# Softmax row sums of an attention layer: the last three key blocks added on VectorE, one accumulator for each query tile

### What does this kernel compute?

```python
x = x + 0.5 * ffn(layernorm(x))
...
q = concat([q_C, rope(q_R)])           # 16 heads, 128 + 64 wide, from a latent of 64
k = concat([k_C, rope(k_R)])
scores = clip(einsum('bhqd,bhkd->bhqk', q, k), -80.0, 80.0)
scores = where(causal, scores, -inf)
weights = softmax(scores / sqrt(192), axis=-1)
attn = einsum('bhqk,bhkd->bhqd', weights, v)
x = x + attn @ W_O.T
...
x = x + 0.5 * ffn(layernorm(x))
```

### What does the change do?

All steps of the second query tile but its first (4) are now added into an accumulator, and each query tile has an accumulator of its own. The ones-matmuls of steps 9, 10 and 11 are gone. The first add of an accumulator now waits for the sum of the same accumulator in the pair before. The rest of the order of each engine is as it was.

```diff
--- before.py
+++ after.py
@@ -49,14 +49,14 @@
 NS = len(STEPS)
 WARM = 16
 NPB = 6
-ACC = (range(KB), range(KB, 2 * KB + 1))
+ACC = (range(KB), range(KB, NS))
 NA = sum(len(steps) - 1 for steps in ACC)
 NG = NS // 2
 UNIT_AT = {0: 0, 1: 1, 3: 2, 5: 3}
-SUMS_BEFORE = {2: ["acc0"], 5: ["acc1", 9]}
+SUMS_BEFORE = {2: ["acc0"]}
 SUMS_AFTER = {1: ["first"]}
-SUMS_NEXT = [10, 11]
-SUM_ORDER = ["first", "acc0", "acc1", 9, 10, 11]
+SUMS_NEXT = ["acc1"]
+SUM_ORDER = ["first", "acc0", "acc1"]
 SCALE = 1.0 / float(np.sqrt(np.float32(DH + DR)))
 CLIP = 80.0
 CLIP_LO, CLIP_HI = float(np.exp(-CLIP * SCALE)), float(np.exp(CLIP * SCALE))
@@ -136,7 +136,7 @@
             [("uq", [P, H, DL], F32), ("uk", [P, H, DL], F32), ("uv", [P, H, DL], F32), ("wo", [P, H, D], F32),
              ("qr", [P, H, DR], F32), ("qs", [P, NP, P], F32)],
             [("pr", [P, NPB, 2, HALF], F32),
-             ("p_acc", [P, 2, HALF], F32),
+             ("p_acc", [P, 2, 2, HALF], F32),
              ("zT", [P, HALF // BT, BT], F32),
              ("rzb", [P, HALF // BT, BT], F32)])
         wr = sb("wr", [P, NC, E_RT])
@@ -535,8 +535,8 @@
 
                 def sums(p, k):
 
-                    first, last = k in ("first", "acc1"), k in ("acc0", NS - 1)
-                    q0, w = {"first": (0, P), "acc0": (P, HALF - P), "acc1": (0, HALF)}.get(k) or columns(k)
+                    first, last = k in ("first", "acc1"), k in ("acc0", "acc1")
+                    q0, w = {"first": (0, P), "acc0": (P, HALF - P), "acc1": (0, HALF)}[k]
                     if first and (p > 0 or k == "acc1"):
                         pe.wait_ge(zT_ready, 2 * p + (k == "acc1"))
                     if k == "first":
@@ -546,10 +546,7 @@
                     if k == "acc1":
                         pe.wait_ge(acc_done, NA * (p + 1))
                     for h in range(2):
-                        if k in ("acc0", "acc1"):
-                            v = p_acc[:, h, q0:q0 + w]
-                        else:
-                            v = pr[:, (0 if k == "first" else NS * p + k) % NPB, h, 0:w]
+                        v = pr[:, NS * p % NPB, h, 0:w] if k == "first" else p_acc[:, k == "acc1", h, q0:q0 + w]
                         ins = nc.tensor.matmul(ps[2][h * DL:(h + 1) * DL, 1, q0:q0 + w], ones[:], v, start=first,
                                                stop=last, skip_group_check=True)
                     ins.then_inc(sum_done, 1)
@@ -740,13 +737,10 @@
                     sc.wait_ge(scores_done, g + 1)
                     if g >= NPB:
                         p, s = divmod(g - NPB, NS)
-                        if s in ACC[0] or s in ACC[1]:
-                            sc.wait_ge(pv_done, g - NPB + 1)
-                            sc.wait_ge(acc_done, accumulated(p, s))
-                            if s == 0:
-                                sc.wait_ge(sum_done, summed(p, "first"))
-                        else:
-                            sc.wait_ge(sum_done, summed(p, s))
+                        sc.wait_ge(pv_done, g - NPB + 1)
+                        sc.wait_ge(acc_done, accumulated(p, s))
+                        if s == 0:
+                            sc.wait_ge(sum_done, summed(p, "first"))
                     w = columns(g % NS)[1]
                     nc.scalar.activation(pr[:, g % NPB, :, 0:w], ps[g % 2][:, :, 0:w], ACT.Exp, scale=SCALE
                                          ).then_inc(exp_done, 1)
@@ -1019,13 +1013,14 @@
                     ve.wait_ge(clip_done, g + 1)
                     q0, w = columns(s)
                     v = pr[:, g % NPB, :, 0:w]
-                    to = p_acc[:, :, q0:q0 + w]
+                    to = p_acc[:, STEPS[s][0], :, q0:q0 + w]
                     if s == 1:
                         if p > 0:
-                            ve.wait_ge(sum_done, summed(p - 1, "acc1"))
+                            ve.wait_ge(sum_done, summed(p - 1, "acc0"))
                         nc.vector.tensor_tensor(to, pr[:, (g - 1) % NPB, :, P:HALF], v, ALU.add).then_inc(acc_done, 1)
                     elif s == KB + 1:
-                        ve.wait_ge(sum_done, summed(p, "acc0"))
+                        if p > 0:
+                            ve.wait_ge(sum_done, summed(p - 1, "acc1"))
                         nc.vector.tensor_tensor(to, pr[:, (g - 1) % NPB, :, :], v, ALU.add).then_inc(acc_done, 1)
                     else:
                         ve.wait_ge(acc_done, accumulated(p, s) - 1)
@@ -1034,7 +1029,7 @@
                 def turn(z):
 
                     p, qt = divmod(z, 2)
-                    ve.wait_ge(sum_done, summed(p, "acc0" if qt == 0 else NS - 1))
+                    ve.wait_ge(sum_done, summed(p, "acc0" if qt == 0 else "acc1"))
                     nc.vector.transpose(zT[:].rearrange("p a b -> p (a b)"), ps[2][:, 1, :]).then_inc(zT_ready, 1)
 
                 def invert(z):
@@ -1100,8 +1095,10 @@
                         turn(2 * p)
                         if more:
                             rotate_low(p + 1, 1)
+                    if i >= 4:
+                        accumulate_rows(2 * k)
+                        accumulate_rows(2 * k + 1)
                     if i == 4:
-                        accumulate_rows(2 * k)
                         invert(2 * p)
                         if more:
                             rotate(p + 1, 2)
```

### Where does the old version spend its time?

The page is one execution under the profiler, slowest core; times in us unless marked ns, Lnnn a source line. Parts: engine busy times, 40 slices in busy tenths (PEclk is TensorE's granted clock), DMA queues, the critical chain, the costliest instruction groups (busy, mean ns, idle before and its releaser), DMA issues.

```text
span 547.3 us, 8452 instructions
## 1 busy us (share of the span) xinstructions
PE 514.2 (94%) x2988; PEld 392.9 (72%) x2988; DVE 451.4 (82%) x955; ACT 219.5 (40%) x339; POOL 104.7 (19%) x98
## 2 busy tenths in 40 slices
PE   5589999998888999999999999999999889999995
PEld 5378999997565666666666665656588679999995
DVE  6668898988857698989899998989744668898986
ACT  2353444443245544443534343544300453444441
POOL 4563443510023000000000000000070013434410
PEclk9698999999897999999999999999999998999999
DMA  7911011000000000000000000000030001111002
GB/s 257 417 49 44 36 56 57 1 2 1 0 1 0 2 0 1 1 1 1 0 1 1 1 1 0 2 1 1 29 125 1 1 3 56 38 56 40 0 2 78
DMA packets 9249, 18.67 MB, mean 34 GB/s; under 512 B 1280, under 2 KB 3328, under 8 KB 9088
## 3 DMA queue, kind: packets, MB, share of 16 engines
q1 hardware_dynamic: 8928, 18.22, 9.8%
q10 hardware_dynamic: 288, 0.02, 0.0%
HBM read 17.20 MB, written 1.05 MB: 33 GB/s over the span
## 4 chain that ended last, share of the span: by engine, by line
PE 87%; DVE 9%; ACT 2%; issue 1%; DMA 1%; POOL 0%; SPq 0%; DVEq 0%
PE ps L227 20%; PE ps L228 18%; PE ps L229 18%; PE ps L531 12%; PE ps L637 5%; PE ps L553 5%; PE ps L503 3%; DVE x L903 2%; PE ps L506 1%; PE ps L406 1%; PE ps L364 1%; DVE xT_lo L852 1%; PE ps L373 1%; DVE m_lo L909 1%; PE ps L472 1%
## 5 line engine op out<-in xcount | busy, mean ns | idle before, releaser
L751 ACT ACTIVATE pr<-ps 128x1024 f32<-128x1024 f32 (+1 forms) x96 | 77.5, 813 | 114.6 <-PE ps L229 113.9
L903 DVE SCALAR_TENSOR_TENSOR x<-ps,g_now,x 128x256 f32<-128x256 f32 x256 | 105.9, 475 | 17.1 <-PE ps L229 16.9
L300 POOL TENSOR_TENSOR w_hi<-w_raw,ones 128x512 fp32r<-128x512 f32 x36 | 38.7, 1074 | 360.6 <-DMA w_raw<-in_ffn 231.5
L227 PE MATMUL ps<-w_hi,m_hi 128*128 128x256 f32 x288 | 82.6, 287 | 6.4 <-DVE m_lo L909 6.4
L229 PE MATMUL ps<-w_hi,m_lo 128*128 128x256 f32 x288 | 82.5, 287 | 0.0
L228 PE MATMUL ps<-w_lo,m_hi 128*128 128x256 f32 x288 | 82.5, 287 | 0.0
L531 PE MATMUL ps<-pr,vv 128*64 128x512 f32 (+3 forms) x384 | 72.2, 497 | 0.0
L680 ACT CAST m_hi<-mm 128x512 fp32r<-128x512 f32 x72 | 44.8, 622 | 60.9 <-PE ps L229 60.7
L674 ACT ACTIVATE mm<-ps 128x512 f32<-128x512 f32 x72 | 43.1, 599 | 58.8 <-PE ps L229 55.7
L227 PEld LDWEIGHTS ps<-w_hi,m_hi 128*128 128x128 f32 x288 | 55.9, 194 | 10.4 <-DVE m_lo L909 5.2
L909 DVE TENSOR_TENSOR m_lo<-mm,m_hi 128x512 fp32r<-128x512 f32 x72 | 62.1, 865 | 0.9
(11 more groups left out here) (125 smaller groups left out, 889.4 us busy)
## 6 DMA issues: line engine op xcount, KB each, us to landing
w_raw<-in_ffn SPq DMA_DIRECT2D x36, 256.0 KB, 2.6
wo<-in_wo SPq DMA_DIRECT2D x1, 2048.0 KB, 13.7
x<-in_x SPq DMA_DIRECT2D x8, 128.0 KB, 2.8
out<-x SPq DMA_DIRECT2D x8, 128.0 KB, 1.9
uq<-in_uq SPq DMA_DIRECT2D x1, 512.0 KB, 6.0
uk<-in_uk SPq DMA_DIRECT2D x1, 512.0 KB, 6.8
qr<-in_qr SPq DMA_DIRECT2D x1, 512.0 KB, 7.7
qs<-in_qs SPq DMA_DIRECT2D x1, 512.0 KB, 8.5
```

The source lines that it names most:

```text
L227: nc.tensor.matmul(o, ah, bh, start=start, stop=False, skip_group_check=True)
L300: nc.gpsimd.tensor_tensor(w_hi[:, slot, :], w_raw[:, slot, :], ones[:, 0:1].to_broadcast([P, EW]), ALU.mult).then_inc(w_cut[f], 1)
L751: nc.scalar.activation(pr[:, g % NPB, :, 0:w], ps[g % 2][:, :, 0:w], ACT.Exp, scale=SCALE).then_inc(exp_done, 1)
L903: nc.vector.scalar_tensor_tensor(out=x[:, t, :], in0=unit_out(m, b), scalar=0.5 if j is None else g_now[:, t, j:j + 1], in1=x[:, t, :], op ...
```

### How long did it take before?

| what | value |
|---|---|
| time, median of 3 runs (lowest to highest) | 545.32 us (545.12 to 546.63) |
| profiled execution: its time / its span | 549.03 us / 547.3 us |
| TensorE busy over the span | 514.2 us (94%) |
| VectorE busy over the span | 451.4 us (82%) |
| ScalarE busy over the span | 219.5 us (40%) |
| GpSimd busy over the span | 104.7 us (19%) |
| all adds of line 1032 into `p_acc`, 40 of them | 38.1 us |
| chain of work that ended last, share by engine | PE 87%, DVE 9%, ACT 2% |

### What did the forecast say?

TensorE paced the loop at 28.8 us a pair; VectorE would pace it after the change. Six middle pairs near +1.2, second pair -1.4, first and last -1.3, tail +0.8: net near -0.7, 544.7 us, range 541 to 549.

### Did it help?

Run time went up by 1.3%.

| | before | changed |
|---|---|---|
| time, median (lowest to highest) | 545.35 us (545.12 to 546.63) | 553.89 us (548.34 to 554.09) |
| ratio, 95% interval | | 1.013 (1.0075 to 1.0186) |
| profiled execution: time / span / mean granted clock | 549.03 / 547.3 us / 0.974 | 548.34 / 546.5 us / 0.987 |
| a middle pair of heads | 28.73 us | 29.13 us |

The change made the kernel slower, by 8.5 us at the median. The two profiled executions do not show it: that of the changed kernel was its fastest, at a mean granted TensorE clock of 0.987, while four other executions of it had 0.972 to 0.975 and took 553.4 to 554.1 us. So the totals of the two traces must not be subtracted; stretches at the same clock can be.

A forecast was written before the change was run, and what follows sets the result against it.

The forecast's parts named there:

- VectorE becomes the pacing engine: Loop over head pairs: VectorE's need rises from 26.64 to near 29.1 us a pair, TensorE's falls to 27.4.
- 28.9 if gaps closed: Loop over head pairs: VectorE's need per pair if some small gaps between its dependent operations close, instead of 29.1 us.
- the term +0.1 to +0.3 a pair: Six middle pairs of heads: each gets 0.1 to 0.3 us longer, together near +1.2 us.
- One pair gives back TensorE's 1.4 us: Second pair, VectorE busy for only 24.70 of 30.80 us: the 1.4 us taken from TensorE are gained.
- The first and the last pair gain 1.3 us, less 0.8 for the tail: Loop's ends: perhaps 1.3 us gained as VectorE rotates fewer queries, 0.8 lost as the last sum awaits two adds.
- TensorE's idle time has a price of its own: Loop over head pairs: TensorE's 1.4 us were to become idle time waiting for clipped probabilities; no clock cost was counted.
- The way to a slower kernel: Middle pairs: VectorE's gaps stay, TensorE's idle time feeds back, 0.7 us more each, 548.5 us; slower by over 0.3%: 0.26.

The follow-up runs named there:

- the second trace: The changed kernel profiled again with nothing edited, against the kernel before: 553.14 us against 545.40, ratio 1.0149.

### Why was the prediction wrong?

The prediction said 544.7 us, range 541 to 549; the kernel took 553.9. It was right that VectorE would become the pacing engine. The step that failed is the end of the loop: the last pair of heads was to gain, and it lost 2.3 to 4.2 us.

**The main cause.** The change takes 1.4 us of sums from TensorE and puts 2.0 us of adds on VectorE, which had only 2.1 us of idle time in a pair of 28.73. VectorE then paces the loop. A pair takes 29.13 us, and TensorE waits for it. With the adds of steps 10 and 11 put back on TensorE a pair took 28.07 us and the kernel 541.8 us, 0.6% faster than before; with all adds kept and 1.0 us of other work taken from VectorE, a pair took 28.13 us and the kernel 544.0 us against 546.1. On top of the slower pairs, 2.4 us in six of them, the last pair costs 2.3 to 4.2 us more than before: TensorE's new pause at its start is followed by a lower clock, and the output projection starts later.

**VectorE becomes the pacing engine: right.** The prediction read from VectorE's timeline that it would need 29.1 us a pair, and a pair took 29.13. Its other figure, 28.9 if gaps closed, and the use of 28.8 for a pair of 28.73 made the term +0.1 to +0.3 a pair; it was +0.40, so six middle pairs cost 2.4 us and not 1.2.

**One pair gives back TensorE's 1.4 us: half right.** The prediction read this from a pair in which VectorE was busy for only 24.70 of 30.80 us and called it the second; it is the first of the eight. It went from 30.95 to 29.5 us. But the kernel with two accumulators and no fewer sums took 30.12 us there, and at the same clock of 0.96 for this pair the changed kernel's first trace has 29.47. So about 0.65 us are shown to come from the sums; the rest of the 1.4 can be the lower clock of this pair in the trace before, 0.94.

**The first and the last pair gain 1.3 us, less 0.8 for the tail: wrong, and this was the step that failed.** For the first pair the gain was counted a second time, since the pair above is the first: with it the sum has nine pairs, and the kernel has eight. The reason given, that VectorE rotates fewer queries there, holds for the last pair alone. This part of the slip can't be more than 1.3 us, and 544.7 + 1.3 would still be 546.0. The rest is the last pair. From its first add to the first residual add it went from 24.89 us to 27.14 in one trace and 29.04 in the other. The 4.15 us of the second trace have three parts:

- At its start, 1.14 us (0.92 in the first trace). The pair has no queries to project for a next one, so TensorE runs out of work and waits 2.03 us for VectorE's clip. A window behind it shows clock 0.69, and matmuls of 512 columns at 0.42 us each in place of 0.23. With idle matmuls added on TensorE the pause was 0.72 us, the clock stayed at 1.00, and this part was 0.3 us shorter than before the change.
- At its end, 1.33 us in both traces. The adds of steps 10 and 11 stand in VectorE's queue ahead of the scaling that the output projection waits for. The prediction saw only that the last sum waits for them, and took 0.8. Besides, the adds and the scaling took longer than elsewhere, 1.86 and 1.75 us in place of 1.21 and 0.68.
- In the output projection, 1.68 us in one trace and none in the other: the clock fell to 0.68 behind the pause at the end.

With the idle matmuls the whole last pair took 25.0 us in two traces, 0.1 more than before. So even at full clock it gave no gain worth counting.

**TensorE's idle time has a price of its own: not in the sum.** The prediction gave TensorE's 1.4 us a value of zero once VectorE paces. They are worth less than zero where they gather into one pause. In the second trace of the changed kernel the stretches of lower clock at 376 to 384 and 400 to 408 us come to 3.4 us of full clock missing, nearly all of it in the last pair; the kernel before had none in its last pair. Laid beside the kernel with two accumulators alone, which took 545.7 us and so stands for the kernel before, that trace is 7.8 us longer: 2.4 in six middle pairs, 4.15 in the last one, 1.5 behind it at a lower clock, and -0.26 up to the end of the first pair. The Trainium skill, TensorE: Matmul & The Clock Gate, "What's actually happening", has the clock fall when the array has been idle. The pause ahead of the last pair agrees in both traces; the pause at the end agrees in one (0.68) and not in the other, where the clock stayed at 1.00. What sets this apart stays open, and so do the 1.5 us: lower clock ahead of the loop and in the second feed-forward moves from execution to execution in both kernels. The nine executions of the changed kernel have a median clock of 0.975, those of the kernel before 0.984.

**The way to a slower kernel.** The prediction's strongest way to a slower kernel was a feedback of 0.7 us into each middle pair, 548.5 us (544.7 + 6 x 0.7 would be 548.9). No such feedback shows: middle pairs took the same 29.13 us in both traces, 0.4 more than before, with VectorE idle for 0.64 of 29.10 us, near the 0.5 that the prediction let stand. More than half of the extra time lay outside the middle pairs.

### What carries over to other kernels?

Before moving work to an engine, add its new need up from start-to-start times and compare it with the other engine's need after the change, piece by piece: here one add of three was worth 0.6% and the next two cost more than they saved. Look at the first and the last round of the loop by themselves, since the work that keeps an engine fed in the middle may be missing there, and an engine's order decides what a new operation delays. Idle time on TensorE isn't free when it gathers into a pause of some microseconds: here one of 2.03 us. Compare traces stretch by stretch, each with its own granted clock, since two with the same mean can have the low clock in different places.

### What did the runs show of the hardware?

A pause of 2.03 us ahead of the last pair was followed by a granted clock of 0.68 and 0.69 in the two traces of the changed kernel, while the pause at the end of the loop (1.34 us ahead of the last sum, 0.50 ahead of the projection) was followed by 0.68 in one execution and 1.00 in another.

VectorE's adds of 512 and 256 columns take 1.21 us inside the loop and 1.86 us in the last pair of the changed kernel, and the 512-wide multiplication that scales the output 1.75 us in place of 0.68. GpSimd runs beside them there, in the second trace of the changed kernel:

```profile
397.96 1.22 POOL L300 TENSOR_TENSOR w_hi<-w_raw,ones 128x512 fp32r<-128x512 f32 x1 [228.90 <-DMA w_raw<-in_ffn]
399.25 1.33 POOL L303 TENSOR_TENSOR w_lo<-w_raw,w_hi 128x512 fp32r<-128x512 f32 x1
```

The transpose behind them, with one input, kept its 0.70 us. The Trainium skill, SBUF — State Buffer, "Who interferes with whom", says that an operation of VectorE with two inputs from this memory and one of GpSimd that reads it block each other; these rows fit it, and so do the other traces. GpSimd's first operation starts 0.55 and 0.37 us after the adds in the two traces of the changed kernel and 0.36 in that of the kernel with shortened scalings, and the adds take 1.87, 1.86 and 1.86 us. It starts 0.81 and 1.03 us after them in the two with idle matmuls, and they take 1.22 us. In the kernel with shortened scalings even a multiplication of 32 columns took 1.25 us, and ended within 0.04 us of the operation of GpSimd beside it; the next one, the same work, took 0.40:

```profile
389.81 1.25 DVE L1049 TENSOR_TENSOR oT<-oT,rzb 128x32 f32<-128x32 f32 x1
```

```profile
389.69 1.33 POOL L303 TENSOR_TENSOR w_lo<-w_raw,w_hi 128x512 fp32r<-128x512 f32 x1
```

No run moved GpSimd's work by itself, so the cause is read from the times and not tried. It would make the end of the loop a dear place for two more adds: together the adds and the first scaling are 1.7 us longer there, and the output projection starts 1.33 us later.
